# A GNN layer on Trainium2: a tenth column of rows stored one by one, two node chunks normalized in another order, and single-row fetches moved to earlier places on ScalarE

## The edit

- A new column, 9 (`SHARED_COL`), is stored row by row too: its first 28 rows by SyncE after its columns 0 to 5, the other 100 by ScalarE ahead of its columns 6 to 8. GpSimd's scatters begin with column 10, so there are 185 of them. SyncE issues 836 row stores in place of 808, ScalarE 484 in place of 384.
- In the third pass ScalarE issues 28 + 2 + 8 row stores for each step in place of 24 + 2 + 6.
- ScalarE's 384 row fetches are spread in another way: three after each of the 12 units of the first three node chunks (none before), 12 + 4 x 10 with each of the first four edge groups and 8 + 4 x 4 with each of the next ones (before, 14 + 4 x 6 with each). The generator `rows_fetched` is moved ahead of that loop, as it stands.
- For the first three node chunks VectorE's order is another one: before, it summed chunk 2, added the products of two units of chunk 0, and then normalized chunk 1; now it normalizes chunk 1, adds those two units, and sums chunk 2. ScalarE's square of chunk 2 comes behind the relu of the first unit of chunk 1, and not ahead of it.
- With an edge group ScalarE does the flags and the exponential of the third pass behind the edges' square root and the node chunk's square, and not ahead of them.

```diff
@@ -47,10 +47,14 @@
 
     ASTORED = 3
     ASTORED_AT_ONCE = 32
-    POOL0 = STORED + ASTORED
+
+    SHARED_COL = STORED + ASTORED
+    SHARED = 28
+    POOL0 = SHARED_COL + 1
 
     AT_SHORT = EP * STORED
-    AT_ACT = AT_SHORT + SHORT
+    AT_SHARED = AT_SHORT + SHORT
+    AT_ACT = AT_SHARED + EP
     STORE_ROWS = AT_ACT + EP * ASTORED
     assert C % G == 0 and CA % G == 0 and 0 < SHORT < EP and EARLY <= G
@@ -598,7 +602,7 @@
                     sp.dma_start(ends[p:p + 1, 0, j, :].bitcast(u8), x_bytes[ds(v, ROW_BYTES)]).then_inc(s_single, 16)
 
 
-            sp.wait_ge(s_row, 1)
+            sp.wait_ge(s_row, 1 + (POOL0 - 1) // N3[0])
             sp.wait_ge(s_row_idx, 16)
             for b in range(XB):
                 sp.wait_ge(s_store[b], 32 * len(range(b, M, XB)))
...
                                  ).then_inc(s_single_scat, 16)
+            for e0 in range(AT_SHARED, AT_SHARED + SHARED, STORED_AT_ONCE):
+                e1 = min(e0 + STORED_AT_ONCE, AT_SHARED + SHARED)
+                _, nodes = nc.values_load_multi_w_load_instructions(
+                    store_idx[:, e0:e1], engines=[mybir.EngineType.SP], min_val=0,
+                    max_val=(N - 1) * ROW_BYTES, skip_runtime_bounds_check_because="a DMA to NOWHERE is skipped")
+                for p, v in enumerate(nodes, e0 - AT_SHARED):
+                    sp.dma_start(out_bytes[ds(v, ROW_BYTES)], base[p:p + 1, SHARED_COL, :].bitcast(u8), bounds_check="skip_entire_dma"
+                                 ).then_inc(s_single_scat, 16)
             sp.wait_ge(s_row, T0[1] + 1)
...
@@ -620,7 +632,7 @@
...
@@ -791,87 +803,6 @@
...
-            node_square(0)
-            for m in range(MBEFORE):
-                if m:
-                    first = CHUNKS[m - 1][0]
-                    node_relu(m - 1, units=(first + 1, first + 2))
-                node_sqrt(m)
-                if m:
-                    node_relu(m - 1, units=(first + 2, first + MU))
-                    if m - 2 + XB < M and m > 1:
-                        node_load(m - 2 + XB)
-                    node_store(m - 1)
-                if m + 1 < MBEFORE:
-                    node_square(m + 1)
-                    node_relu(m, units=(CHUNKS[m][0], CHUNKS[m][0] + 1))
-            node_relu(MBEFORE - 1)
-            node_load(MBEFORE - 2 + XB)
...
-            for at, p1, c, n in ((0, EP, 0, STORED), (AT_SHORT, SHORT, POOL0, 1), (AT_ACT, EP, STORED, ASTORED)):
...
+            node_square(0)
+            for m in range(MBEFORE):
+                if m:
+                    first = CHUNKS[m - 1][0]
+                    node_relu(m - 1, 3, units=(first + 1, first + 2))
+                node_sqrt(m)
+                if m:
+                    node_relu(m - 1, 3, units=(first + 2, first + MU))
+                    if m - 2 + XB < M and m > 1:
+                        node_load(m - 2 + XB)
+                    node_store(m - 1)
+                if m + 1 < MBEFORE:
+                    if m == 0:
+                        node_square(m + 1)
+                    node_relu(m, 3, units=(CHUNKS[m][0], CHUNKS[m][0] + 1))
+                    if m:
+                        node_square(m + 1)
+            node_relu(MBEFORE - 1, 3)
...
+            for at, p1, c, n in ((0, EP, 0, STORED), (AT_SHORT, SHORT, POOL0, 1), (AT_SHARED, EP, SHARED_COL, 1), (AT_ACT, EP, STORED, ASTORED)):
...
+            def rows_stored():
+                act.wait_ge(s_row_idx, 16)
+                act.wait_ge(s_row, 1 + (POOL0 - 1) // N3[0])
+                for b in range(XB):
+                    act.wait_ge(s_store[b], 32 * len(range(b, M, XB)))
+                for e0 in range(AT_SHARED + SHARED, STORE_ROWS, ASTORED_AT_ONCE):
+                    e1 = min(e0 + ASTORED_AT_ONCE, STORE_ROWS)
+                    _, nodes = nc.values_load_multi_w_load_instructions(
+                        store_idx[:, e0:e1], engines=[mybir.EngineType.Activation],
+                        min_val=0, max_val=(N - 1) * ROW_BYTES, skip_runtime_bounds_check_because="a DMA to NOWHERE is skipped")
+                    for e, v in enumerate(nodes, e0):
+                        if e < AT_ACT:
+                            p, j = e - AT_SHARED, SHARED_COL
+                        else:
+                            p, j = (e - AT_ACT) // ASTORED, STORED + (e - AT_ACT) % ASTORED
+                        act.dma_start(out_bytes[ds(v, ROW_BYTES)], base[p:p + 1, j, :].bitcast(u8), bounds_check="skip_entire_dma"
+                                      ).then_inc(s_act_scat, 16)
...
@@ -898,15 +916,15 @@
                     node_store(m - 1)
                 act.wait_ge(s_ecent, g + 1)
                 nc.scalar.activation(sqe[:, :, 0:n, :], xce[:, :, 0:n, :], ACT.Square).then_inc(s_esq, 1)
-                fetch_some(14 if g < NG - 3 else EP * FETCHED)
-                if t is not None:
-                    third_flags(t)
-                    third_exp(t)
+                fetch_some((12 if g < GA else 8) if g < NG - 3 else EP * FETCHED)
                 act.wait_ge(s_evar, g + 1)
                 nc.scalar.activation(stde[:, 0:2 * n], vare[:, 0:2 * n], ACT.Sqrt, scale=1.0 / F, bias=eps[0:EP, :]).then_inc(s_estd, 1)
                 if m < M:
                     node_store(m - 1)
                     node_square(m)
+                if t is not None:
+                    third_flags(t)
+                    third_exp(t)
                 edge_relu(g, 0)
                 if m < M:
                     node_sqrt(m)
@@ -920,12 +938,12 @@
                 if g == GA - 1:
                     softmax_exp(0)
                 if m < M:
-                    node_relu(m, 6)
+                    node_relu(m, 10 if g < GA else 4)
                 if m - 1 + XB < M:
                     node_load(m - 1 + XB)
                 if m == M - 1:
 
-                    act.wait_ge(s_scat_dram, 48)
+                    act.wait_ge(s_scat_dram, 64)
                     act.dma_start(store_idx, scat_rows.rearrange("(a p) w -> a (p w)", a=1)).then_inc(s_row_idx, 16)
 
             store_some(32)
@@ -940,17 +958,17 @@
                     act.wait_ge(s_bz, 1)
                     nc.scalar.activation(border_er, border_er, ACT.Exp).then_inc(s_bexp, 1)
                 else:
-                    store_some(24)
+                    store_some(28)
                 third_turn(t)
                 store_some(2)
                 third_rows(t)
                 if t + 1 < NG3:
                     third_flags(t + 1)
-                    store_some(6)
+                    store_some(8)
                     third_exp(t + 1)
             for _ in stored:
                 pass
-            act.wait_ge(s_act_scat, 16 * (STORE_ROWS - (AT_ACT)))
+            act.wait_ge(s_act_scat, 16 * (STORE_ROWS - AT_SHARED - SHARED))
 
         @block.tensor
         def _(pe):
@@ -1297,25 +1315,29 @@
                     yield
 
 
-            norm = node_norm(0)
-            next(norm)
-            next(norm)
-            for m in range(MBEFORE):
-                adds = node_adds(m - 1) if m else iter(())
-                following = node_norm(m + 1) if m + 1 < MBEFORE else iter(range(2))
-                early = m + 1 < XB
-                if early:
-                    next(following)
-                next(adds, None)
-                next(adds, None)
-                next(norm)
-                next(norm)
+            norms = [node_norm(m) for m in range(MBEFORE)]
+            next(norms[0])
+            next(norms[0])
+            next(norms[1])
+            next(norms[0])
+            next(norms[0])
+            next(norms[1])
+            for m in range(1, MBEFORE):
+                adds = node_adds(m - 1)
+                if m == 1:
+                    next(norms[m])
+                    next(norms[m])
+                next(adds)
+                next(adds)
+                if m + 1 < MBEFORE:
+                    next(norms[m + 1])
+                if m > 1:
+                    next(norms[m])
+                    next(norms[m])
                 for _ in adds:
                     pass
-                if not early:
-                    next(following)
-                next(following)
-                norm = following
+                if m + 1 < MBEFORE:
+                    next(norms[m + 1])
 
             def edge_norm(g):
                 c0, n = GROUPS[g]
```

More of the change, by code:

```diff
@@ L622, in _ @@
                                  ).then_inc(s_single_scat, 16)
-            sp.wait_ge(s_single_scat, 16 * (EP * STORED + SHORT))
+            sp.wait_ge(s_single_scat, 16 * (EP * STORED + SHARED + SHORT))
         @block.gpsimd
@@ L791, in node_load, with rows_fetched, fetch_some @@
                 move(act, m, True)
+            def rows_fetched():
+                act.wait_ge(s_far, 2)
+                for e0 in range(0, EP * FETCHED, AT_ONCE):
+                    e1 = min(e0 + AT_ONCE, EP * FETCHED)
+                    _, nodes = nc.values_load_multi_w_load_instructions(
```

(17 more changed lines are left out.)

## The program it belongs to

```python
h = maximum(layernorm(x), 0)                              # 100000 x 32
en = (h @ W2s + b2s)[src];  ev = (h @ W2d + b2d)[dst]      # per edge, 2 heads x 32
e = sum(leaky_relu(en + ev) * attn, -1)
alpha = segment_softmax(e, dst)
msg = softmax(en * edge_attr * alpha, -1)
g_sum = segment_sum(msg, dst).sum(heads)
out = x + (h + g_sum) @ W1 + b1
```

## The kernel as it stood

| quantity | value |
|---|---|
| time, median of 3 runs | 726.46 us (725.63 to 726.76) |
| time of the profiled execution | 726.31 us |
| its span | 724.7 us |
| busy: GpSimd (POOL) | 545.4 us, 75% of the span |
| busy: VectorE (DVE) | 492.8 us, 68% |
| busy: TensorE (PE) matmuls | 322.7 us, 45% |
| busy: ScalarE (ACT) | 179.1 us, 25% |
| mean granted TensorE clock | 0.692 |

### Profiler output for the unedited kernel

One profiled execution on the slowest core, in us unless ns is written; L12 is line 12 of the kernel. 1 busy time (PEld: TensorE's weight loads), 2 busy tenths in 40 slices (PEclk: granted clock), 3 DMA queues, 4 the chain that ended last, 5 costly groups with the idle time before them and its releaser, 6 DMA issues.

```text
span 724.7 us, 11074 instructions
## 1 busy us (share of the span) xinstructions
PE 322.7 (45%) x1873; PEld 263.1 (36%) x1873; DVE 492.8 (68%) x785; ACT 179.1 (25%) x265; POOL 545.4 (75%) x574
## 2 busy tenths in 40 slices
PE   0046728467466472728283746275411212115510
PEld 0036627355446352616263535254301212114410
DVE  6964478788784877777776857466578786799400
ACT  1222221223321324242424223313111212131100
POOL 6777777777777777777777777777776777777776
PEclk9996769697776695968587776676755555555555
DMA  2996461523411414041413112100000000000000
GB/s 60 300 183 110 129 128 17 128 56 87 120 22 33 109 22 119 15 128 15 126 17 97 16 30 55 44 11 8 9 9 10 13 13 13 14 13 14 13 13 11
DMA packets 29139, 42.22 MB, mean 58 GB/s; under 512 B 16342, under 2 KB 25561, under 8 KB 25812
## 3 DMA queue, kind: packets, MB, share of 16 engines
q10 hardware_dynamic: 6435, 22.85, 10.8%
q0 software_dynamic: 18176, 8.78, 8.1%
q1 hardware_dynamic: 4457, 9.88, 6.2%
HBM read 26.06 MB, written 16.04 MB: 58 GB/s over the span
## 4 chain that ended last, share of the span: by engine, by line
ACTq 28%; PE 19%; DVE 17%; issue 12%; ACT 10%; POOL 10%; DMA 4%; SPq 0%; POOLq 0%; DVEq 0%
ACTq L884 14%; POOL out_dram L699 10%; ACTq L864 6%; PE ps_s L1071 6%; ACTq L879 3%; DVE varm L1281 3%; PE ps_om L984 2%; PE ps_te L1005 2%; DVE xcm L1288 2%; DMA xm<-in_x_dram 2%; PE ps_tm L971 2%; ACTq L859 2%; ACT sqm L752 2%; DMA out_dram<-xm 1%; DVE leak L1357 1%
## 5 line engine op out<-in xcount | busy, mean ns | idle before, releaser
L636 POOL DMA_INDIRECT ends<-in_x_dram,dst_idx x195 | 185.5, 952 | 59.5 <-issue 59.5
L699 POOL DMA_INDIRECT out_dram<-ends,scat_idx x186 | 181.7, 977 | 58.4 <-issue 56.1
L636 POOL DMA_INDIRECT ends<-in_x_dram,src_idx x185 | 175.5, 949 | 58.3 <-issue 56.2
L1005 PE MATMUL ps_te<-ident,xce 128*128 128x128 f32 x98 | 27.5, 435 | 142.8 <-DVE xce L1349 133.9
L984 PE MATMUL ps_om<-w_blocks,htm 128*125 128x128 f32 x400 | 86.7, 345 | 0.0
L1296 DVE TENSOR_TENSOR xm<-ps_om,xm 125x512 f32<-125x512 f32 x50 | 33.9, 688 | 67.3 <-PE ps_om L984 67.3
L984 PEld LDWEIGHTS ps_om<-w_blocks,htm 128*125 128x125 f32 x400 | 73.1, 229 | 0.0
L1005 PEld LDWEIGHTS ps_te<-ident,xce 128*128 128x128 f32 x98 | 17.5, 217 | 150.1 <-DVE xce L1349 136.4
L1029 PE MATMUL ps_te<-ident,ends 128*128 128x128 f32 x49 | 13.5, 394 | 108.0 <-ACT ends L836 103.0
L971 PE MATMUL ps_tm<-ident,xcm 125*128 125x125 f32 x184 | 33.7, 313 | 50.2 <-DVE xcm L1288 23.7
L983 PE MATMUL ps_om<-bias_parts,ones 128*125 128x128 bf16 x200 | 49.5, 247 | 6.4 <-ACT htm L765 6.4
(11 more groups left out here) (218 smaller groups left out, 832.2 us busy)
## 6 DMA issues: line engine op xcount, KB each, us to landing
ends<-in_x_dram SPq DMA_DIRECT2D x976, 0.1 KB
out_dram<-ends SPq DMA_DIRECT2D x808, 0.1 KB
out_dram<-xm ACTq DMA_DIRECT2D x12, 896.0 KB
xm<-in_x_dram ACTq DMA_DIRECT2D x9, 896.0 KB
ends<-in_x_dram ACTq DMA_DIRECT2D x384, 0.1 KB
out_dram<-ends ACTq DMA_DIRECT2D x384, 0.1 KB
ends<-in_x_dram,dst_idx POOLq DMA_INDIRECT x195, 2.5
out_dram<-ends,scat_idx POOLq DMA_INDIRECT x186, 2.1
```

The source lines that it names most:

```text
L636: nc.gpsimd.indirect_dma_start(ends[:, side, j, :], None, x, bass.IndirectOffsetOnAxis(ap=idx[:, j:j + 1], axis=0)).then_inc(done, 16)
L699: nc.gpsimd.indirect_dma_start(out, bass.IndirectOffsetOnAxis(ap=idx, axis=0), of, None, bounds_check=largest, oob_is_err=False).then_inc( ...
L1005: t = nc.tensor.transpose(ps_te[:, o * EP:(o + 1) * EP], flat(xce[:, side, c + a * G:c + (a + 1) * G, :]), ident[0:EP, 0:EP])
```

## Expected

GpSimd's indirect DMAs and SyncE's row stores were taken to set the end almost together; 726.5 less 1.3 (one scatter) and 2.3 (waits) gives 722.9, plus 0.5 for a late queue: 723.4 us, range 721.6 to 729.5.

## Timing with the edit

New time over old: 1.003, so close to no change.

The changed kernel takes 729.04 us (median; 725.47 to 731.60), the kernel before in the same comparison 726.41 us (724.21 to 729.13). The ratio is 1.003 with a 95% interval of 1.0016 to 1.0044: slower by 0.3%, where 723.4 us had been forecast. The profiled execution took 728.81 us, with a span of 727.2 us.

What follows compares the result with a forecast made beforehand.

Steps and rivals of the forecast that it cites:

- SyncE starts its stores 9 to 11 us earlier and ends where it did: SyncE's row stores: its wait from 453.9 to 462.8 us shrinks with the chain 10 us ahead, offsetting 8.8 us more stores.
- The room that SyncE had: End of the kernel before: SyncE issues its last row store at 721.3 us, 1.3 us earlier than GpSimd's end.
- GpSimd 1.28 us and 2.3 us earlier: GpSimd's queue: one scatter fewer saves 1.28 us, and waits for VectorE's finished rows vanish, saving 2.3 us.
- the 722.9 us that the prediction gave for GpSimd alone: Whole time: 726.5 us less GpSimd's 1.3 and 2.3 us, before 0.5 us for a queue that ends late.
- The chain of edge groups 10 us ahead: Node chunks and edge groups: 36 of ScalarE's 384 fetches moved ahead of the edges gain about 10 us, an estimate.
- way to be slower: ScalarE's 14 more fetches per early group lie on the chain; SyncE starts at 465 us, about 734 us; slower 0.25.
- SyncE's 28 rows at 0.315 us, 8.8 us: SyncE's row stores: 28 more at 0.315 us each add 8.8 us to its queue.
- ScalarE's last store at 719 us, "just in time": ScalarE's row stores: 100 more cost 30 us, less the 10 gained, so the last goes at about 719 us.
- The price of 30 us for 100 rows: ScalarE's 100 further row stores at 0.303 us each (9.08 us for 30) take 30 us.

## Looking back

### Why the prediction was wrong

**The main cause.** The change takes one scatter of 1.3 us from GpSimd's full queue and gives its 128 row stores to two others. SyncE had about 2 us to spare: the span before ended 3.4 us behind its last store (721.3 and 724.7 us), and 1.2 us are enough when SyncE is last. ScalarE, which had ended at 699 us, was filled up to 718.4. SyncE's last store went out at 726.0 us in place of 721.3, behind GpSimd's last scatter at 718.7, and set the end. The order and the fetch places alone, with the column back on GpSimd, took 724.2 us (0.9975 of the kernel before, 0.9962 to 0.9989), the whole change 729.0 us (1.003, 1.0016 to 1.0044): the column on two row-store queues costs 4.0 us. With SyncE's 28 rows left out the kernel took 725.1 us (0.9987, 0.9968 to 1.0006), so these rows explain 3.1 us of it. With ScalarE's 100 left out as well it took 722.2 us (0.9947, 0.9929 to 0.9965). In ratios times 726 us: the new order and fetch places give -1.8 us, the column off GpSimd -2.0, ScalarE's 100 rows +2.9, SyncE's 28 rows +3.1; together +2.2. Each has an uncertainty of 1 to 2 us from the intervals. The two terms in the middle are the weakest, as the run without any of the column was on another chip, where GpSimd's last gather came 1.9 us earlier, before any row was stored.

**"SyncE starts its stores 9 to 11 us earlier and ends where it did": the step that failed.** It started 3.4 us earlier and ended 4.7 us later. The prediction took the wait from 453.9 to 462.8 us as room to be won. The wait did go: the node store for which SyncE had waited came 5.9 us earlier. But the prediction left the other end of that wait where it was. SyncE's own 976 row fetches fill its queue up to it, and they ended at 459.1 us, not 453.6. Of the 8.9 us of the wait 5.5 were lost that way, and 3.4 are left. Even with fetches ending at 453.6 us the start would have been at 456 us, after 2.2 us for the first row numbers: that is the least favourable end of what was claimed, and 11 us could not be had at all.

**The room that SyncE had.** The prediction put SyncE's last issue 1.3 us ahead of GpSimd's end. The lines of before give 1.8 us: it ended at 721.28 us, and GpSimd's last scatter at 722.07 + 0.97 = 723.04 us.

**GpSimd 1.28 us and 2.3 us earlier: right.** Its last scatter starts 3.4 us earlier and its wait for VectorE's rows has gone. Where nothing of the column is stored, the time is 722.2 us, near the 722.9 us that the prediction gave for GpSimd alone.

**The chain of edge groups 10 us ahead: too much.** The sum given for it does not come out: 36 fetches at 0.235 us of issue and as much in between are 17 us and not 10. Moving 36 fetches ahead of the edges is worth more than was claimed. With them put back into the first four groups the last node chunk's store came 13.8 us later, 0.38 us for each fetch, and the kernel took 743.8 us. Yet the last store came only 5.9 us earlier in the changed kernel, and 0.4 us earlier in a profile with the same order up to there. The stores of the third, the sixth and the last node chunk show where the lead went. Before:

```profile
102.46 0.79 ACTq L559 DMA_DIRECT2D out_dram<-xm  x2
...
195.37 0.79 ACTq L559 DMA_DIRECT2D out_dram<-xm  x2
...
459.32 0.79 ACTq L559 DMA_DIRECT2D out_dram<-xm  x2
```

After:

```profile
97.60 0.79 ACTq L563 DMA_DIRECT2D out_dram<-xm  x2
...
207.75 0.79 ACTq L563 DMA_DIRECT2D out_dram<-xm  x2
...
453.42 0.79 ACTq L563 DMA_DIRECT2D out_dram<-xm  x2
```

The chain is 4.9 us ahead at the start of the edges, and 12.4 us behind after three of the four groups that got 14 more fetches each. The groups after them, which got 14 fewer each, give all of that back. So the 14 fetches more do lie on the chain, as the prediction's way to be slower had it. That way left out what the later groups gain.

**SyncE's 28 rows at 0.315 us, 8.8 us: nearly right, with some luck.** They took 7.9 us, 5.6 of it for the issues and 2.3 for loading row numbers. Most of these issues were of the cheap kind (a median of 73 ns where the other stores have 222), which the prediction did not look at: 22 of the 28 rows are skipped, while it is about half of the 768.

**ScalarE's last store at 719 us, "just in time": the place was right (718.4 us), the conclusion was not.** The price of 30 us for 100 rows can be read in three ways. Against the order and fetch places alone (690.3 us) the last store is 28.1 us later, against the column left out (683.0 us) 35.4 us, and with the column alone put into the kernel before (699.1 to 733.7 us) 34.6 us. The lead of 10 us correspondingly comes out as 8.8 or 16.1 us, so that the right sum may owe something to luck. With SyncE's rows left out the three queues issued their last DMA at 717.2, 718.2 and 719.3 us, all within 2.1 us. That kernel ranged over 4.3 us, the one without ScalarE's rows too over 1.0. Which queue was last in the longer executions was not seen, as only one of each kernel is profiled. That ScalarE has no room is shown by the kernel with all 128 rows on it: 733.6 us, with its queue running to 727.6 us.

**The way to be slower** was told as SyncE starting at 465 us again, with about 734 us. That is what the kernel with the column alone did (465.6 us, 735.0 us), and there ScalarE at 733.7 us and a GpSimd that waited 12.1 us for finished rows came on top. In the changed kernel about half of it came true: SyncE ended 4.7 us later, not 8.8. The chance of 0.25 for slower was too low: GpSimd's gain was bounded at 3.6 us, while the two other queues were certain to grow by 8 and 30 us and depended on one uncertain lead to pay for it.

**What stays open** is why SyncE's fetches ended later. In the two profiles with the old order they ended at 453.6 and 455.1 us, in six with the new one at 456.3 to 459.1 us. Most of the delay is there early: the 81st fetch starts at 76.7 and 77.8 us with the old order, at 78.7 us with the new order and no early fetches of ScalarE, and at 79.2 to 80.7 us in the five profiles with both. So the new order and the early fetches each seem to have a part. Between 20 and 60 us the DMA engines are full (a mean busy share of 1.01 before and 1.03 after), and SyncE gets its fetches out slowly: 66 in 46.4 us before and in 49.8 us after, 0.70 and 0.76 us each, against 0.38 us each for 61 of them from 76.7 us on in the kernel before. That the full DMA engines are what holds it up is likely and was not tried.

### What to carry to other kernels

Before work is moved off a saturated queue, write down when each of the other queues issues its last DMA: here SyncE had 2 us left, and 1.3 us was to be gained. A wait in a queue can be won only down to the end of the work that the same queue has ahead of it. The Trainium skill, "Perfetto Trace Analysis", section "DMA Optimizations", says that balancing DMAs over the engines that can issue them may help where issuing is the bottleneck. Here it did not help, as none of the three had room: with the column on GpSimd the kernel takes 724.2 us, shared between the two others 729.0 us, on ScalarE alone 733.6 us.

### What the hardware showed that I had not expected

- A row store whose target is out of range is skipped, and cheaper to issue: 73 or 78 ns on SyncE where others have 222 or more, and about 95 ns on ScalarE where others have 224. Which rows are skipped can be worked out from the reference's `dst` by the kernel's own rule (a row goes out where its edge is the last of its node, unless the node's edges reach back into the partition before). Of SyncE's 28 rows of column 9 that leaves 6, and in the changed kernel's profile just those 6 are long and the other 22 short. It fits 767 of SyncE's 768 stores of columns 0 to 5, of which 378 are short, and 482 of ScalarE's 484. So the price of a row store in a queue depends on how many of its rows are skipped.
- Row stores from ScalarE cost more than their 0.224 us median: 98 of them back to back took 37.12 us, 0.38 us each, with the loads of row numbers in between. SyncE's 768 took 242.1 us, 0.315 us each, in the kernels with 384, 484 and 512 row stores on ScalarE alike (242.0, 242.1 and 241.9 us): ScalarE's further stores did not slow SyncE's queue.
- The last indirect gather of GpSimd, which comes before all row stores, starts at 478.3 to 480.5 us in the eight profiles, though GpSimd does the same up to there. Differences of 1 to 2 us between single profiles are of that size.
